# Attention and Fourier filter on 8 cores: DFT tables from casting DMAs, wide value chunks, a longer warm-up, another order of loads

### Which function is being tuned?

```python
# x: (8, 768, 32, 32) float32; per core: 768 channels x 1024 positions
def _L0_conv_ref(x, w_qkv, b_qkv, w_proj, b_proj):   # 12 heads of 64
    t = x.reshape(B, C, N).transpose(0, 2, 1)
    qkv = t @ w_qkv + b_qkv
    q, k, v = ...
    attn = softmax(einsum('bhnd,bhmd->bhnm', q, k) * SCALE)
    o = einsum('bhnm,bhmd->bhnd', attn, v)
    return (o @ w_proj + b_proj) as (B, C, H, W)

def _L1_conv_ref(x, w1, b1, w2, b2):                 # 8 blocks of 96 channels
    xf = rfft2(x, norm='ortho')
    xf = xf @ w1 + b1        # complex, within a block
    xf = xf * (abs(xf) > 0.01)
    xf = xf @ w2 + b2
    return irfft2(xf, norm='ortho')

x = x + _L0_conv_ref(_gn(x), ...)                    # _gn: group norm, 32 groups
x = x + _L1_conv_ref(_gn(x), ...)
```

### What was edited?

Two tables, df and di, are computed on the host as two tables each, high and low part, and three DMAs from GpSimd's queue write them in float32r straight to their places; staging, copies and subtractions on the chip are gone. Value chunks 0 and 1 (PAIR) are multiplied together in items of 512 columns, so that there are 40 items instead of 48; a third buffer holds weight parts (in the space of att.pl, which attention uses later), and the splits and loads of chunks move accordingly. The averaging matmuls write 128 columns (the two of the input repeated) instead of 2, and the first warm-up has 16 matmuls instead of 10. In attention the load of the next value tile stands behind the load of the shift row in SyncE's queue.

```diff
@@ -103,7 +103,8 @@
             for n, i in enumerate(ins):
-                mm = pe.matmul(self.sums(at)[:, b, :], self.same[:, i, :], self.parts[:, SAME_PAIRS[i][0], :],
+                parts = self.parts[:, SAME_PAIRS[i][0]:SAME_PAIRS[i][0] + 1, :]
+                mm = pe.matmul(self.ps[:, at + 2 * b:at + 2 * b + P], self.same[:, i, :], parts.broadcast_to([P, D, 2]),
                                start=(n == 0), stop=(n == len(ins) - 1))
@@ -297,17 +298,33 @@
     FIRST = MT
+    PAIR = (2, 3)
+    SLOT = (1, 2, 0, 1, 2, 0, 1, 0, 1)
     items, starts = [], []
     for ci, (kind, part) in enumerate(CHUNKS):
+        if ci == PAIR[1]:
+            starts.append(starts[PAIR[0]])
+            continue
         starts.append(len(items))
         items += [(ci, h, m) for h in range(2) for m in range(MT)] if kind != "v" else [(ci, c, None) for c in range(NT)]
+
+    def next_splits(ci, n):
+        if ci == 1:
+            return (((2, range(0, 4)),), ((2, range(4, 6)), (3, range(0, 2))), ((3, range(2, 6)),))[n] if n < QT else ()
+        after_ci = PAIR[1] + 1 if ci == PAIR[0] else ci + 1
+        return ((after_ci, range(2 * n, 2 * n + 2)),) if ci > 0 and n < QT and after_ci < len(CHUNKS) else ()
+
+    bank = lambda s: s if s < 2 * FIRST else (s - len(items)) % 6
+    def freed(ci):
+        before = [c for c in range(ci) if SLOT[c] == SLOT[ci]][-1:]
+        return [c for c in range(len(CHUNKS)) if c > before[0] and starts[c] > starts[before[0]]][0] if before else None
     ITEMS = att.QKV_ITEMS = len(items)
...
     TURN_AT = LEAD_AT[NT - 1] + 2
-    WARM = (10, 4, 6)
+    WARM = (16, 4, 6)
     SCORES_AT = (ITEMS - 2, ITEMS - 1)
-    HEAD_LOADS_AT = [*range(starts[2] + 2, starts[2] + 8), *range(starts[3] + 4, starts[5], 2), *range(starts[5], starts[5] + 6)]
+    HEAD_LOADS_AT = [*range(starts[2] + 2, starts[2] + 8), *range(starts[4], starts[4] + 6), *range(starts[5], starts[5] + 6)]
     with ExitStack() as ctx:
@@ -316,7 +333,8 @@
         split = mem.xt[:, :].rearrange("p (r a t n) -> p a r t n", r=2, a=2, t=CT)
-        wh, wl = split[:, 0, :, :, :], split[:, 1, :, :, :]
+        third = att.pl[:, :, :].rearrange("p r n -> p (r n)")[:, 0:2 * CT * CW].rearrange("p (a t n) -> p a t n", a=2, t=CT)
+        wh, wl = ([split[:, a, 0, :, :], split[:, a, 1, :, :], third[:, a, :, :]] for a in range(2))
         ob = mem.x1[:, 0:RING, :].bitcast(F32R)
@@ -382,9 +400,10 @@
                 r = s % RING
-                if s == starts[ci] and ci + 2 < len(CHUNKS):
-                    sp.wait_ge(wl_done, CT * (ci + 1))
-                    load_w(sp, ci + 2)
+                for cn in range(2, len(CHUNKS)):
+                    if (s == starts[cn - 2] if cn - 2 != PAIR[1] else s == starts[PAIR[1]]):
+                        sp.wait_ge(wl_done, CT * (cn - 1))
+                        load_w(sp, cn)
                 if s == starts[2] + 2:
@@ -427,12 +447,12 @@
             def split_weight(ci, t):
-                act.activation(wh[:, 1 - ci % 2, t, :], wst[:, ci % 2, t, :], ACT.Copy, scale=rstd[:, t:t + 1]).then_inc(wh_done, 1)
+                act.activation(wh[SLOT[ci]][:, t, :], wst[:, ci % 2, t, :], ACT.Copy, scale=rstd[:, t:t + 1]).then_inc(wh_done, 1)
...
                 act.wait_ge(w_loaded[ci % 2], 16 * ((ci + 1) // 2))
-                if ci >= 2:
-                    act.wait_ge(mm_done, starts[ci - 1])
+                if freed(ci) is not None:
+                    act.wait_ge(mm_done, starts[freed(ci)])
                 for t in ts:
@@ -474,12 +494,13 @@
                     b = (0 if kind == "q" else CT) + part * MT + m
-                    act.activation(ob[:, r, 0:HALF], ps[:, s % BANKS, :], ACT.Identity, bias=bias[:, b:b + 1]).then_inc(hi_done, 1)
+                    act.activation(ob[:, r, 0:HALF], ps[:, bank(s), :], ACT.Identity, bias=bias[:, b:b + 1]).then_inc(hi_done, 1)
                 else:
-                    dst = ob[:, r, 0:2 * CW].rearrange("p (g k e) -> p g k e", g=VH, k=2)[:, :, 1, :]
-                    act.activation(dst, ps[:, s % BANKS, 0:CW].rearrange("p (g e) -> p g e", g=VH), ACT.Copy).then_inc(hi_done, 1)
-                if s - starts[ci] < QT and 1 <= ci < len(CHUNKS) - 1:
-                    split_weights(ci + 1, range(2 * (s - starts[ci]), 2 * (s - starts[ci]) + 2))
+                    heads = VH * (2 if ci in PAIR else 1)
+                    dst = ob[:, r, 0:2 * D * heads].rearrange("p (g k e) -> p g k e", g=heads, k=2)[:, :, 1, :]
+                    act.activation(dst, ps[:, bank(s), 0:D * heads].rearrange("p (g e) -> p g e", g=heads), ACT.Copy).then_inc(hi_done, 1)
+                for cn, ts in next_splits(ci, s - starts[ci]):
+                    split_weights(cn, ts)
                 if s == TURN_AT:
@@ -579,15 +601,17 @@
                 ci, a, m = items[s]
-                r, w = s % BANKS, 1 - ci % 2
+                r, w = bank(s), SLOT[ci]
                 for k in terms:
-                    xx, ww = ((xh, wh), (xh, wl), (xl, wh))[k]
+                    xx, of = ((xh, 0), (xh, 1), (xl, 0))[k]
+                    ww = (wh, wl)[of][w]
                     first, last = (t == 0 and k == 0), (t == CT - 1 and k == 2)
                     if m is not None:
-                        mm = pe.matmul(ps[:, r, :], ww[:, w, t, m * P:(m + 1) * P], xx[:, t, a, :], start=first, stop=last)
+                        mm = pe.matmul(ps[:, r, :], ww[:, t, m * P:(m + 1) * P], xx[:, t, a, :], start=first, stop=last)
                     else:
                         h, n = divmod(a * P, HALF)
-                        mm = pe.matmul(ps[:, r, 0:CW], xx[:, t, h, n:n + P], ww[:, w, t, :], start=first, stop=last)
+                        cols, out_of = (split[:, of, :, t, :], ps[:, r, :]) if ci in PAIR else (ww[:, t, :], ps[:, r, 0:CW])
+                        mm = pe.matmul(out_of, xx[:, t, h, n:n + P], cols, start=first, stop=last)
                 return mm
@@ -627,9 +651,10 @@
                 if s in starts:
-                    pe.wait_ge(wl_done, CT * (items[s][0] + 1))
-                if s >= BANKS:
-                    pe.wait_ge(lo_done, s - BANKS + 1)
+                    pe.wait_ge(wl_done, CT * (items[s][0] + (2 if items[s][0] == PAIR[0] else 1)))
+                before = [p for p in range(s) if bank(p) == bank(s)][-1:]
+                if before:
+                    pe.wait_ge(lo_done, before[0] + 1)
                 if s in SCORES_AT:
@@ -682,8 +707,6 @@
                     attention_loads(sp, att, qk_scr, g + HB, r)
-                    sp.wait_ge(pv_done, after(i, 2 * ST, 2 * (r * NT + NT) - 1))
-                    v_load(sp, att, v_scr, g + HB, r)
                 if g < HEADS - 1:
@@ -691,6 +714,9 @@
                         shift_load(sp, att, g + 2)
+                    if g + HB < HEADS:
+                        sp.wait_ge(pv_done, after(i, 2 * ST, 2 * (r * NT + NT) - 1))
+                        v_load(sp, att, v_scr, g + HB, r)
                     sp.wait_ge(rec_done, g + 1)
@@ -971,19 +993,15 @@
                 sp.dma_start(x1[:, t, :], x[t * P:(t + 1) * P, :]).then_inc(x_loaded[t], 16)
-            for n, (p, t) in enumerate(D_TILES):
-                if n >= 2:
-                    sp.wait_ge(d_lo, n - 1)
-                sp.dma_start(stage(n), df_in[:, p, t, :]).then_inc(d_loaded[n % 2], 16)
...
                 pool.tensor_tensor(wl[:, t, cols[h]], wp[:, t, cols[h]], f(wh[:, t, cols[h]]), ALU.subtract).then_inc(wl_done, 1)
-            for n, (p, t) in enumerate(D_TILES):
-                pool.wait_ge(d_hi, n + 1)
-                pool.tensor_tensor(df[:, 1, p, t, :], stage(n), f(df[:, 0, p, t, :]), ALU.subtract).then_inc(d_lo, 1)
+            pool.wait_ge(att.pv_done, after(TURNS, 2 * ST, -1))
+            for a in range(2):
+                pool.dma_start(df[:, a], df_in[:, a]).then_inc(flt.d_loaded, 16)
             pool.wait_ge(norm_done, 1)
@@ -1000,9 +1018,6 @@
                     split += 1
-            for n, (p, t) in enumerate(D_TILES):
-                act.wait_ge(d_loaded[n % 2], 16 * (n // 2 + 1))
-                act.activation(df[:, 0, p, t, :], stage(n), ACT.Copy).then_inc(d_hi, 1)
             group.scalar_6(act)
@@ -1130,8 +1144,7 @@
-        late = sb("f_late", [P, DCH * QUAD])
-        raw = late[:, :].rearrange("p (c n) -> p c n", c=DCH)
+        late = sb("f_late", [P, 2 * QUAD + 2 * HALF])
         so = late[:, 0:2 * QUAD].rearrange("p (r n) -> p r n", r=2)
@@ -1194,12 +1207,10 @@
             sp.wait_ge(flt.p_mm_done, PROJECT_ITEMS)
-            sp.wait_ge(flt.d_lo, 2 * QTILES)
             for j in range(2, QB):
...
             load_w2(0, QB - 1)
-            sp.dma_start(raw, di_in).then_inc(c_loaded, 16)
             for k in range(TURNS):
@@ -1284,7 +1295,7 @@
                 if k == 0 and t == 0 and par == 0:
-                    pe.wait_ge(c_lo, 3)
+                    pe.wait_ge(c_loaded, 16)
                 pe.wait_ge(un_done, after(k, EI, 2 * t + par - 2))
@@ -1381,11 +1392,6 @@
-            def split_inverse(n):
```

(54 more changed lines are left out.)

1 line of the change is left out of this document (removed).

### Where does the old version spend its time?

The page is one execution under the profiler, slowest core; times in us unless marked ns, Lnnn a source line. Parts: engine busy times, 40 slices in busy tenths (PEclk is TensorE's granted clock), DMA queues, the critical chain, the costliest instruction groups (busy, mean ns, idle before and its releaser), DMA issues.

```text
span 614.6 us, 8810 instructions; the slowest of 8 cores (609.9 to 614.6 us)
## 1 busy us (share of the span) xinstructions
PE 594.2 (97%) x3175; PEld 494.2 (80%) x3175; DVE 439.9 (72%) x635; ACT 380.1 (62%) x618; POOL 125.0 (20%) x148
## 2 busy tenths in 40 slices
PE   6999999999999999999999999999998999999996
PEld 5789999888886777777777777777777878899996
DVE  4764334544457898898898898895696977987777
ACT  2554222223258888988988988889852036874772
POOL 3100000000030202211211110011083415945005
PEclk9899999999999999999999999999999899999999
DMA  8276988773247954745764672500044017123002
GB/s 230 84 204 206 268 215 240 210 214 136 109 147 192 223 118 104 176 91 143 165 130 116 142 140 86 119 19 18 19 134 162 0 32 206 30 74 123 1 2 102
DMA packets 62018, 78.87 MB, mean 128 GB/s; under 512 B 10100, under 2 KB 44788, under 8 KB 61848
## 3 DMA queue, kind: packets, MB, share of 16 engines
q1 hardware_dynamic: 60104, 72.89, 45.1%
q0 software_dynamic: 1872, 5.43, 2.9%
HBM read 51.96 MB, written 26.29 MB: 127 GB/s over the span
## 4 chain that ended last, share of the span: by engine, by line
PE 79%; DVE 9%; ACT 5%; issue 3%; DMA 3%; SPq 0%; DVEq 0%; ACTq 0%
PE a_ps L587 16%; PE a_ps L590 8%; PE a_ps_m L192 7%; PE a_ps L720 6%; PE a_ps L722 6%; PE a_ps L721 6%; PE a_ps L238 6%; PE a_ps L239 6%; PE p_ps L1069 6%; PE f_ps_b L1278 3%; PE f_ps_f L1241 3%; PE f_ps_i L1300 2%; PE f_ps_a L1259 2%; ACT x L249 1%; DMA o_raw<-in_x 1%
## 5 line engine op out<-in xcount | busy, mean ns | idle before, releaser
L226 DVE TENSOR_REDUCE a_mx<-a_ps_m 128x1 fp32r<-128x1024 f32 x96 | 117.0, 1218 | 30.4 <-PE a_ps_m L192 29.4
L266 DVE TENSOR_TENSOR a_pl<-x,xt 128x1024 fp32r<-128x1024 f32 x96 | 117.8, 1227 | 18.6 <-ACT xt L257 17.7
L249 ACT ACTIVATE x<-a_ps 128x1024 f32<-128x1024 f32 x96 | 97.6, 1017 | 22.1 <-PE a_ps L239 18.6
L257 ACT ACTIVATE xt<-x 128x1024 fp32r<-128x1024 f32 x96 | 101.7, 1059 | 2.7
L587 PE MATMUL a_ps<-vd,xt 128*128 128x512 f32 x288 | 88.1, 394 | 0.0
L238 PE MATMUL a_ps<-a_q,a_k 128*128 128x512 f32 x192 | 75.8, 395 | 1.0 <-ACT x L249 0.9
L720 PE MATMUL a_ps<-xt,vd 128*128 128x512 f32 x192 | 76.0, 396 | 0.5 <-ACT x L284 0.5
L722 PE MATMUL a_ps<-a_pl,vd 128*128 128x512 f32 x192 | 75.6, 394 | 0.0
L721 PE MATMUL a_ps<-xt,vd 128*64 128x512 f32 x192 | 75.6, 394 | 0.0
L239 PE MATMUL a_ps<-a_q,a_k 128*128 128x512 f32 x192 | 75.2, 392 | 0.0
L587 PEld LDWEIGHTS a_ps<-vd,xt 128*128 128x128 f32 x288 | 54.5, 191 | 11.9 <-issue 0.3
(11 more groups left out here) (177 smaller groups left out, 1029.9 us busy)
## 6 DMA issues: line engine op xcount, KB each, us to landing
qk_scr<-x SPq DMA_DIRECT2D x24, 512.0 KB, 3.5
a_q<-qk_scr SPq DMA_DIRECT2D x36, 256.0 KB, 6.0
a_k<-qk_scr SPq DMA_DIRECT2D x36, 256.0 KB, 6.4
wp<-in_L_conv_w_qkv SPq DMA_DIRECT2D x8, 768.0 KB, 8.0
v_scr<-x SPq DMA_DIRECT2D x24, 256.0 KB, 4.3
vd<-v_scr SPq DMA_DIRECT2D x12, 512.0 KB, 8.4
w_scr<-xt POOLq DMA_DIRECT2D x8, 509.2 KB, 4.5
rb<-rec_scr SPq DMA_DIRECT2D x12, 256.0 KB, 3.6
```

Of the source, the lines that this page charges most:

```text
L226: dve.reduce_max(att.mx[:, r, c:c + 1], att.ps_m[:, :], axis=AX.X).then_inc(att.max_read, 1)
L249: act.activation(att.prob[:, s % RP, :], att.ps_s[:, s % RS, :], ACT.Exp, scale=1 / math.sqrt(D)).then_inc(att.exp_done, 1)
L257: act.activation(att.ph[:, s % RP, :], att.prob[:, s % RP, :], ACT.Copy).then_inc(att.hi_done, 1)
L266: dve.tensor_tensor(att.pl[:, w, :], att.prob[:, w, :], f(att.ph[:, w, :]), ALU.subtract).then_inc(att.lo_done, 1)
```

### How long did it take before?

| | before |
| --- | --- |
| median of 3 runs | 618.21 us |
| the profiled execution's own time | 616.61 us |
| its span on the slowest core | 614.6 us (cores 609.9 to 614.6) |
| mean granted TensorE clock, by core | 0.989 to 0.994 |
| TensorE busy / VectorE / ScalarE / GpSimd | 594.2 / 439.9 / 380.1 / 125.0 us |
| chain of waits: TensorE / VectorE / ScalarE / issue / DMA | 79% / 9% / 5% / 3% / 3% |
| DMA queues: hardware / software | 72.89 MB / 5.43 MB |

### What was predicted before the run?

TensorE was taken to bound the kernel where the change acts, except in three short places. Terms 1.4 + 1.5 + 1.7 + 1.6 = 6.2 us took about 617.7 to 611.5 us, range 606.5 to 617.

### Faster or slower?

The kernel now needs 0.96% less time.

| | before | after |
| --- | --- | --- |
| median of 6 runs | 617.75 us | 611.04 us (610.97 to 612.68) |
| ratio | | 0.9904, 95% interval 0.9887 to 0.9921 |
| the profiled execution's own time | 616.61 us | 612.68 us |
| its span on the slowest core | 614.6 us | 610.9 us (cores 605.1 to 610.9) |
| mean granted TensorE clock, by core | 0.989 to 0.994 | 0.993 to 0.998 |

A forecast was written before the change was run, and what follows sets the result against it.

The forecast's parts named there:

- The start: At the kernel's start, six more warm-up matmuls and averages of 128 columns should keep the clock up: 1.5 us net.
- Its parts, 1.4 and 0.9 less 1: At the start: 1.4 us on six warm-up matmuls, 0.9 on the average, less about 1 us delay of the first average.
- The value chunks: In the q/k/v stage, 144 wide matmuls (33.1 us) replace 288 narrow ones (34.4 us): about 1.4 us, no wait expected.
- The projection: In the projection, without GpSimd's table subtractions two VectorE three-column steps on the chain no longer take 1.28 us: 1.7 us.
- The filter: In the filter stage, the inverse table's subtraction and three ScalarE copies go, where VectorE carries the chain: estimate 1.6 us.
- The order of the loads: In attention, the order of shift and value loads changes nothing, as attention has no such wait.
- The way to slower: Casting DMAs for the inverse table's 2.6 MB take 65 us at 40 GB/s; TensorE stands for 25, time 640 us.

### Why the prediction came out, and where its steps missed

Forecast: 611.5 us in 606.5 to 617, from four terms that sum to 6.2 us. Measured: 611.04 us, 6.7 less than the median of before and 6.6 by the means. The main cause of the gain is not one part but three: the longer warm-up, the wide value chunks and the tables that need no splitting on the chip. With the start undone alone in the changed kernel the mean of the cores' median span rose by 1.5 us, with the value chunks undone by 1.4 and with the tables undone by 1.7 (standard errors 0.4 to 0.7), with the order of the loads undone by 0.1. In the time itself, which is the slowest core's, the start weighs most: the four rose it by 3.6, 1.9, 2.7 and 1.5 us. These effects sum to more than the change gained; the few runs may do that, or a slowest core that is not a sum of parts.

The profiled executions, one each, say where it lies. By the means of eight cores the span fell by 3.7 us: 0.5 up to the first value product, 1.9 in the value products, 0.9 in attention, 0.6 in the projection, 0.1 on the way to the first inverse product; 0.3 were lost between the value products and the first score product. Over all compared runs the slowest core gained 6.0 us and the core median 3.9: before, some cores had waits and slow-clock stretches that others lacked (its slowest had 1.9 us of waiting and a lower clock at 478 us in the projection, and 0.9 us at 186 us).

The sum came near by luck in part. The forecast had 0.8 us too much in the filter and at least 0.7 too much in the projection, and nothing in attention, where 0.9 were gained, nor for what the slowest core gains beyond a middle one (2.1).

**The start, forecast 1.5 us: right in size for a middle core, half right in mechanism.** It was said that a longer warm-up and wider averages keep the clock up, that the warm-up delays the first average by about 1 us, and that the splits of x soon limit. Its parts, 1.4 and 0.9 less 1, make 1.3. With both undone the granted clock fell to 0.50 at about 13 us, for 6.8 us on seven of eight cores, and the first value product came 1.3 us later. But the averages have no part in it: with the averages narrow and the warm-up long, the clock did not fall on any core and the time was 0.9886 of the kernel before's. The delay is 0.6 us (the first average starts at 12.1 us by core median, 11.5 with the start undone). Splits did limit: from the first product on the way to the first value product takes 36.2 us with the clock low in it and 36.1 with it high, and VectorE carries the chain from 16 to 23 us. What the forecast did not see is that the slowest core loses 3.6 us without the long warm-up: single cores then have mean clocks down to 0.984, as in the kernel before, and none is below 0.992 with it. Where in the kernel it is lost is in no trace but that of before, with one fall of 3.4 us at 478 us on the slowest core; why the start should matter there is open.

**The value chunks, forecast 1.4 us and no wait for them: the total right by luck, its parts not.** The forecast priced a wide product at 0.230 us, the average in the q stretch, and let two narrow ones of 0.120 become one. The wide value products stand 0.227 apart, and the value stretch shrank by 1.9 us on every core, 52.2 to 50.3. Three costs were not seen, 1.1 us together. Weight parts in the third buffer make the matmuls of the second chunk 0.234 us apart instead of 0.227, about 0.5 us. The first wait for group statistics in the filter takes 0.3 us longer, for a reason not found. And six loads for the second head, now one behind another among the narrow value items, hold up the value stores: ScalarE waits 4.3 to 5.3 us a core for stores to land, and in five kernels with this order of loads (the changed one and four variants of it) TensorE waited 0.3 to 2.0 us for a row maximum on ten of 40 cores (on one of eight in the changed kernel), 0.3 us a core there. With those loads at every other item ScalarE's waiting was 1.3 us a core, and TensorE waited on none of eight. On the other side, a wait of 0.7 to 0.9 us for the first exponentials, on four cores of before and on five with the chunks undone, is on none after: 0.7 us by the mean of eight cores. Why the wide chunks remove it was not found. So 1.9 less 1.1 plus 0.7, 1.5 us, is near the forecast by chance.

**The projection, forecast 1.7 us: right in mechanism, too large.** Forecast was that without the table subtractions on GpSimd two VectorE steps on the chain no longer stretch. Undoing the tables costs 1.0 us there by the means of eight cores (57.03 to 58.06), and from before to after it fell by 0.6 (57.65 to 57.03). The step that failed was to take the slowest core for all: its TensorE waited 1.95 us for the statistics, one other core 0.9, and the other six less than 0.25. In the kernel with the tables undone GpSimd's subtraction of 1.34 us held VectorE's three-column steps until it ended. The Trainium skill, SBUF — State Buffer, section "SBUF: two separate sides", has VectorE and GpSimd share one port pair under an exclusive lock held for a whole instruction, also for a VectorE operation with two SBUF inputs against a GpSimd operation that reads SBUF; the trace agrees, with ends at 470.53 and 470.55 us.

**The filter, forecast 1.6 us: this term was twice too large.** It was an estimate, not worked out from rows, for the inverse table's subtraction and three ScalarE copies that go. On cores whose clock stayed up the way from the first forward to the first inverse product is 40.5 us, and 41.4 with the tables undone (41.3 before), 0.8 less. The step that failed was to take the whole stretch as held up by this subtraction: it lay under the last two of VectorE's six writes of f_hh (2.02 and 1.49 us, 0.72 each without it), while the other four (0.71 to 1.27) and all writes of f_hf (1.08 on average) stayed as they were, under other work of GpSimd. Of the 2.1 us that VectorE saves, 0.8 reach TensorE.

**The order of the loads, forecast 0 as attention has no such wait: the number holds by the core median, the reason does not.** A value tile lands in 4.6 us instead of 8.8, and undoing the order moves the core median by 0.1 us. But two cores of before stood 0.7 and 1.3 us ahead of a score product at 284 us, and the slowest, on which the forecast was read, 0.1; they are the three on which the value tile, then ahead of the shift row in the queue, took longest to land (9.9 to 11.4 us). With the order undone no tile took over 9.5 us there and none waited, so whether the order removed those waits stays open.

**The way to slower**, slow casting DMAs at 40 GB/s, did not come: the inverse table's 2.6 MB were issued at 501.0 us and landed in 13.9, 188 GB/s, 26 us ahead of the first inverse product (on the slowest core). No row had the 40 GB/s.

### What carries over to other kernels?

When TensorE starts up on small matmuls with pauses between them, try a longer warm-up first: six more matmuls of 512 columns held the clock here, with a pause of up to 1.2 us behind them, and making the small ones wider was not needed. When a stretch of narrow items carries both stores from a ring and loads for a later stage, spread the loads: the ring's writer waits for landings. And on eight cores look at each core's stretches, not at the slowest's alone: a third of what the slowest core gained (2.1 of 6.0 us) is not in the median core, and the projection's term, read on the slowest core, came out too large by 0.7 us or more.

### What did the runs show of the hardware that was not expected?

- The distance of matmuls differed with where the weights lie: 0.234 us against 0.227 for 512 columns at the same clock, the same products and another buffer of the weights. The order of PSUM banks differed too, but the wide value products go through all six banks at 0.227. As the streamed operand, in the third value chunk, the same buffer costs nothing: 0.120 us for 256 columns, as with the other. Why is open.
- The clock also falls once in the filter stage, at 529 to 536 us, for 3.4 us as a rule, on four of eight cores before and four after, on none in the run with narrow averages. A core with one such fall takes 42.1 us to the first inverse product instead of 40.5. The slowest core after, in windows:

```profile
530.00:534.00 4.00, 2.77 (x24) 2.60 (x23) 3.72 (x9) 2.15 (x6) 1.69 (x2) 0.99 0.00 0
534.00:537.40 3.40, 3.40 (x18) 3.40 (x16) 1.59 (x3) 2.22 (x5) 0.00 (x0) 0.51 0.00 0
537.40:545.00 7.60, 7.60 (x70) 7.60 (x69) 5.96 (x14) 5.64 (x14) 0.00 (x0) 1.00 0.25 64
```

  TensorE was busy 2.77 of the 4 us ahead of it, and 18 matmuls ran in 3.4 us at clock 0.51. That it decides between the 611.0 and the 612.7 us of the changed kernel's runs fits the 1.5 us and was not tested.
